# Two attention layers of a graph network on one Trainium2 core: adds and sums issued singly, one index copy a block, no idle products

## The chip, the cores and the metric

One core of a Trainium2 chip runs the whole program. Its engines work side by side, each in the order of its own instruction stream: TensorE (PE, matrix products; PEld is its loading of weights), VectorE (DVE), ScalarE (ACT), GpSimd (POOL, which here issues the gathers) and SyncE (SP, which issues plain transfers). They wait for each other through semaphores. The metric is device time in microseconds (us), the median of several runs.

## What is computed

A graph of 3125 nodes and 53125 edges (25000 drawn edges, both ways, and one loop a node) goes through four layers, each with a residual. The change concerns the second and the third, both of the attention kind; `src` and `dst` are the ends of an edge, `c` below is `dst`.

```python
# second layer (l1): dot-product attention, 8 heads of 32
sim = jnp.einsum('hed,hed->eh', q[:, c, :], k[:, r, :]) * scale
m = jax.ops.segment_max(sim, c, num_segments=bs)
p = jnp.exp(sim - m[c])
s = jax.ops.segment_sum(p, c, num_segments=bs)
out_e = (p / s[c]).T[..., None] * v[:, r, :]
agg = segment_sum(out_e over edges, by c);  x = x + agg @ Wo.T + bo
# third layer (l2): additive attention
logits = leaky_relu(a_src[src] + a_dst[dst], 0.2)
ex = jnp.exp(logits - seg_max[dst]);  alpha = ex / denom[dst]
out = segment_sum(xl[src] * alpha[:, :, None], dst);  then layer norm
```

## The kernel before

The edges are sorted by one end and padded into chunks of 128, so that the edges of a chunk belong to nodes of one 128-row tile of nodes. `attend_phase` is called twice, as `l1` (`dots`, scores by products of query and key rows, 264 columns of sums) and as `l2` (`keep_largest`, scores by adding two parts, 272 columns). Four chunks (`G`) are a group, four groups a block (`SB` = 16 chunks), and there are 28 blocks (`NS`). For each block the kernel

- gathers the rows of the source nodes, one indirect transfer a chunk (L1111, GpSimd), into a ring of eight slots of a group each, that is two blocks; a slot may be filled again when its old group has been weighed (`s_values`);
- fetches the rows of the query side by a product with a 0/1 matrix (L1226 in l1, L1229 in l2, TensorE) and makes scores on VectorE, `score_first` (L1331; L1335 and L1338 in l2) and `score_second` (L1346; L1350);
- stages the scores (L1201, ScalarE), transposes them (L1264, TensorE) and finds the running maxima of each node with two scans (L1354, VectorE), two small scans over the ends of the 16 chunks, and two scans again with what is carried in; TensorE transposes the ends (L1279), the carries (L1288 to L1290) and the maxima (L1297) in between;
- subtracts the maxima (L1443), takes the exponentials (L1184, ScalarE), scales the first tile of sums by what the maximum has grown (L1452, L1455), and weighs the gathered rows, `weigh` (L1377), a group at a time;
- sums the weighed rows of each chunk by a product with a 0/1 matrix into one PSUM bank (L1257, `sum_up`) and adds the bank into the tile of sums in SBUF (L1370, `add`). Neighbouring chunks may belong to the same tile, so each add waits for the one before (`s_added`), and each sum for the add that frees its bank (`BACK`, how many adds back; there are three banks in l1 and four in l2).

The order is written out by hand in one `period` function per engine, called once a block with `old` (the block that is weighed and summed), `new` (the next, which is scored) and `after` (the one behind it). Before the change VectorE adds groups 0, 1 and 2 of `old` as runs of four near the end of its period, each run between two weighings or score steps, and group 3 at the start of the following period, one add between the first two scans and three in a run behind them. TensorE sums whole groups in the same order, with the query rows between. Ahead of groups 0, 2 and 3 it multiplies an identity matrix 14, 10 and 10 times (L1251, `IDLE_TURNS`) into a bank that the sum overwrites. ScalarE copies the gather's indices in four copies a block, a group each (L1119, `name_ahead`).

## Time and profile before

| | us |
|---|---|
| median of 3 runs (4477.8 to 4481.1) | 4479.01 |
| the profiled execution | 4476.55 |
| its span, first to last instruction | 4474.8 |
| ahead of l1 (0 to 1572.9 of the span) | 1572.9 |
| l1 (1572.9 to 2401.0) | 828.1 |
| projections and norm between the two (2401.0 to 2544.0) | 143.0 |
| l2 (2544.0 to 3226.0) | 682.0 |
| norm, message layer and update behind them | 1248.8 |

The five stretches are windows of the profiled span. "Busy" is the time in which an engine worked; idle time is put down to what ended it, the releaser, which is inferred from semaphore events: where an instruction waited for several, the last by the profile is named. "Issue" is time in which the engine waited for nothing that the profile shows. The granted clock is 1.00 at 2.4 GHz and 0.50 at 1.2 GHz. In a row with a count over 1 the duration is that of the whole run of equal instructions. In a row of busy time by stretch the columns are: the stretch, its length, busy us and instructions of PE, PEld, DVE, ACT and POOL, the granted clock, the share of the DMA engines, GB/s.

### The profile page before, as it was taken

What the parts mean: (1) busy time and instruction counts of PE and PEld (TensorE: products, weight loads), DVE (VectorE), ACT (ScalarE), POOL (GpSimd) and SP (SyncE); (2) the same over time, 40 slices, a digit from 0 to 9 for tenths busy, and PEclk for the clock granted to TensorE, in tenths of its full rate; (3) what the DMA queues carried; (4) which work ended last, traced back from release to release, by engine and by line L of the source; (5) the groups of instructions that cost most, each with busy time, mean ns of one, the idle gap of its engine ahead of it and who ended that gap; (6) DMA issues with size and microseconds to landing.
All of it is one profiled execution on the core that took longest, in us unless ns stands there. A gap on an engine that the chain in (4) does not pass through costs nothing. (4 is left out here: it accounts for less than half of the span.)

```text
span 4474.8 us, 63352 instructions
## 1 busy us (share of the span) xinstructions
PE 2667.8 (60%) x10953; PEld 1674.0 (37%) x10999; DVE 2805.3 (63%) x5762; ACT 1880.8 (42%) x5248; POOL 2298.9 (51%) x2227
## 2 busy tenths in 40 slices
PE   0000000155556767777776367677538999999798
PEld 0000000133344445555553255555414444444365
DVE  7700000355555578888887677777776888888545
ACT  0122222133333145555551266666313777777421
POOL 0877777277775065556660177777301555555200
PEclk9999999977778989899998778788769999999899
DMA  4011113733333265555561244444323666666500
GB/s 126 6 7 7 7 7 13 86 103 105 103 103 71 77 194 168 164 167 169 169 157 41 77 119 117 116 118 116 51 73 122 176 176 175 175 175 175 166 0 29
DMA packets 342123, 470.54 MB, mean 105 GB/s; under 512 B 163843, under 2 KB 247616, under 8 KB 341930
## 3 DMA queue, kind: packets, MB, share of 16 engines
q0 software_dynamic: 127648, 356.11, 29.7%
q1 hardware_dynamic: 209777, 106.07, 10.2%
q10 hardware_dynamic: 4640, 7.73, 0.5%
q8 instruction: 19, 0.31, 0.0%
q14 instruction: 39, 0.32, 0.0%
HBM read 426.33 MB, written 43.22 MB: 105 GB/s over the span
## 5 line engine op out<-in xcount | busy, mean ns | idle before, releaser
L1823 POOL DMA_INDIRECT x_nodes<-dst_table,m_idx x440 | 416.8, 947 | 592.4 <-ACT m_idx L1831 299.6
L1111 POOL DMA_INDIRECT l_gathered<-value_key_table,l_idx x448 | 470.5, 1050 | 459.2 <-ACT l_idx L1119 329.1
L1111 POOL DMA_INDIRECT l_gathered<-xl_table,l_idx x448 | 454.8, 1015 | 378.3 <-ACT l_idx L1119 195.9
L384 POOL DMA_INDIRECT rec_b<-row_b,at_b x425 | 527.2, 1240 | 228.9 <-ACT row_b L373 119.7
L977 POOL DMA_INDIRECT l_gathered<-h_table,l_idx x440 | 417.5, 949 | 224.9 <-issue 112.5
L1543 PE MATMUL l_ps_sums<-l_values,l_is_lane 128*128 128x257 f32 x880 | 320.8, 527 | 326.4 <-ACT l_values L1519 326.4
L1370 DVE TENSOR_TENSOR sums<-sums,l_ps_sums 128x264 f32 (+1 forms) x896 | 384.8, 429 | 165.1 <-PE l_ps_sums L1257 92.3
L1925 PE MATMUL m_ps_sums<-x_nodes 128*128 128x512 f32 x880 | 467.2, 613 | 11.9 <-ACT x_nodes L1854 4.3
L1912 PE MATMUL m_ps_hidden<-src_parts,m_lane_is 128*128 x880 | 417.6, 556 | 5.0 <-issue 3.6
L1543 PEld LDWEIGHTS l_ps_sums<-l_values,l_is_lane 128*128 128x128 f32 x880 | 218.8, 260 | 428.0 <-issue 296.2
L686 PE MATMUL ps_order_turn<-ident,lane_rows_f 110*128 110x110 f32 x4 | 1.0, 405 | 621.9 <-DVE lane_rows_f L706 621.9
L1992 DVE TENSOR_TENSOR x_nodes<-x_nodes,m_ps_hidden 128x512 f32<-128x512 f32 x440 | 302.2, 687 | 103.9 <-PE m_ps_hidden L1915 81.9
L1882 ACT ACTIVATE x_nodes<-x_nodes 128x512 f32<-128x512 f32 x440 | 277.6, 631 | 191.6 <-DVE x_nodes L1992 186.6
L451 DVE RECIPROCAL rstd<-dev 128x26 f32<-128x26 f32 x1 | 0.3, 316 | 549.4 <-ACT dev L376 549.4
L1567 DVE TENSOR_TENSOR sums<-sums,l_ps_sums 128x257 f32 x440 | 186.0, 423 | 239.1 <-PE l_ps_sums L1543 235.6
L372 ACT COPY at_b<-pos_b 125x1 int32 (+1 forms) x425 | 81.3, 191 | 578.8 <-DMA rec_b<-row_b,at_b 523.3
L1257 PE MATMUL l_ps_sums<-x_nodes 128*128 128x264 f32 x896 | 261.7, 417 | 88.7 <-DVE sums L1370 58.3
L1226 PE MATMUL l_ps_rows<-query,wvkq 128*128 x896 | 282.5, 465 | 42.0 <-DVE l_ps_scan L1470 23.6
L1974 DVE TENSOR_TENSOR sums<-sums,m_ps_sums 128x512 f32 x440 | 299.7, 681 | 5.1 <-PE m_ps_sums L1925 1.8
L1257 PE MATMUL l_ps_sums<-l_values,l_is_lane 128*128 128x272 f32 x896 | 273.6, 462 | 17.3 <-issue 13.2
L1226 PEld LDWEIGHTS l_ps_rows<-query,wvkq 128*128 128x128 f32 x896 | 196.0, 233 | 103.3 <-issue 72.7
L686 PEld LDWEIGHTS ps_order_turn<-ident,lane_rows_f 110*128 110x128 f32 x4 | 0.7, 217 | 622.0 <-DVE lane_rows_f L706 622.0
(321 smaller groups left out, 5986.4 us busy)
## 6 DMA issues: line engine op xcount, KB each, us to landing
l_lane_row<-lane_rows_a SPq DMA_DIRECT2D x224, 128.0 KB, 3.1
m_lane_row<-lane_rows SPq DMA_DIRECT2D x88, 160.0 KB, 3.9
l_gathered<-value_key_table,l_idx POOLq DMA_INDIRECT x448, 3.8
l_gathered<-xl_table,l_idx POOLq DMA_INDIRECT x448, 3.1
l_gathered<-h_table,l_idx POOLq DMA_INDIRECT x440, 2.7
x_nodes<-dst_table,m_idx POOLq DMA_INDIRECT x440, 4.0
rec_b<-row_b,at_b POOLq DMA_INDIRECT x425, 2.7
value_key_table<-p_slots SPq DMA_DIRECT2D x26, 256.0 KB, 2.0
```

Of the source, the lines that this page charges most:

```text
L384: pool.indirect_dma_start(k.rec_b, bass.IndirectOffsetOnAxis(at_b[:, j:j + 1], 0), row_b[:, j, :], None).then_inc(s_done[j], 16)
L977: pool.indirect_dma_start(gathered[:, u, j, :], None, table, bass.IndirectOffsetOnAxis(idx[:, u, j:j + 1], 0)).then_inc(s_landed[u], 16)
L1111: pool.indirect_dma_start(gathered[:, c, j, :], None, table, bass.IndirectOffsetOnAxis(idx[:, c, j:j + 1], 0))\
L1226: ins = nc.tensor.matmul(ps_rows[:, u, j, 0:part_w], lane_is[:, u, j, :], tile_ap(of_dst, tiles[j]), start=True, stop=True)
L1257: nc.tensor.matmul(ps_sums[:, BANK[q % 2][j], 0:sum_w], is_lane[:, q, j, :], values[:, q, j, :], start=True, stop=True).then_inc(s_sums, 1)
L1370: nc.vector.tensor_tensor(to, to, ps_sums[:, BANK[q % 2][j], 0:sum_w], ALU.add).then_inc(s_added, 1)
L1543: nc.tensor.matmul(ps_sums[:, G * u + j, 0:width], is_lane[:, u, j, :], values[:, u, j, :], start=True, stop=True).then_inc(s_sums, 1)
L1823: pool.indirect_dma_start(gathered[:, c, :], None, table, bass.IndirectOffsetOnAxis(idx[:, u, j:j + 1], 0))\
L1912: nc.tensor.matmul(ps_hidden[:, j, :], lane_is[:, u, j, :], parts[:, at(tile, 1), part, :].rearrange("p o d -> p (o d)"), start=(part == 0 ...
L1925: nc.tensor.matmul(ps_sums[:, m % 2, :], is_lane[:, m % ring, :], gathered[:, m % ring, :], start=True, stop=True).then_inc(s_ps_sums, 1)
L1974: nc.vector.tensor_tensor(to, to, ps_sums[:, m % 2, :], ALU.add).then_inc(s_sums, 1)
L1992: nc.vector.tensor_tensor(gathered[:, m % ring, :], gathered[:, m % ring, :], ps_hidden[:, j, :], ALU.add).then_inc(s_added, 1)
```

## The change

VectorE adds only group 0 of `old` in its own period, one add at a time: behind the second weighing, behind the third, between the two halves of the fourth score step, and behind it. Groups 1 to 3 move into the following period (`earlier`), there too one at a time: between scans, between the halves of score steps, between the small chained operations. TensorE issues single sums in the matching order between single query rows. The idle products go. `BACK` of the third chunk of an even group in l1 becomes 5. In l2 VectorE waits for all sums of the earlier block before it writes the largest scores into `values`. The tile numbers of a group are still read once a group. ScalarE copies the sixteen index columns of the block after next at once, at the start of its period.

```diff
-    BACK = ((2, 2, 3, 3), (3, 3, 3, 3)) if dots else ((4, 4, 4, 4), (4, 4, 4, 4))
-
-    IDLE_TURNS = (14, 0, 10, 10)
+    BACK = ((2, 2, 5, 3), (3, 3, 3, 3)) if dots else ((4, 4, 4, 4), (4, 4, 4, 4))
...
-                        pool.wait_ge(s_idx, g + 1)
+                        pool.wait_ge(s_idx, 2 * i + c // SG + 1)
...
-                def name_rows(g, slot):
-                    nc.scalar.copy(idx[:, slot, :], k.src_at[:, at(g * G, G)]).then_inc(s_idx, 1)
...
+                def name_rows(block):
+                    slots = idx[:, block.c:block.c + SG, :].rearrange("p q j -> p (q j)")
+                    if block.n >= 2:
+                        for c in range(block.c, block.c + SG):
+                            act.wait_ge(s_landed[c], 16 * G * block.a)
+                    nc.scalar.copy(slots, k.src_at[:, at(block.group(0) * G, SB)]).then_inc(s_idx, 1)
...
+                    if after:
+                        name_rows(after)
                     if new:
                         turned_lanes(new, 2)
-                        name_ahead(new, 0)
...
-                def sum_up(block, q):
+                def sum_up(block, q, *chunks):
...
-                    if IDLE_TURNS[q]:
-                        bank_is_free(0)
-                        for n in range(IDLE_TURNS[q]):
-                            nc.tensor.matmul(ps_sums[:, BANK[q % 2][0], 0:P], k.ident_b[:, :], k.ident_b[:, :], start=True,
-                                             stop=True)
-                    pe.wait_ge(s_lane, g + 1)
-                    pe.wait_ge(s_values, g + 1)
-                    for j in range(G):
-                        bank_is_free(j)
...
+                    rows = rows_of_query(new, 1) if new else no_rows
+                    sums_of(earlier, 1, 3)
                     if old:
                         pe.wait_ge(s_local, s + 1)
                         nc.tensor.transpose(back[:, :, 0:SB], line[:, 0:1], k.ident[:, :])
                         nc.tensor.transpose(ahead[:, :, 1:], line[:, P - 1:P], k.ident[:, :]).then_inc(s_ends, 1)
...
+                    row_of(rows, 0, 1)
+                    sums_of(earlier, 2, 0)
+                    row_of(rows, 2)
+                    sums_of(earlier, 2, 1, 2)
+                    row_of(rows, 3)
+                    rows = rows_of_query(new, 2) if new else no_rows
+                    sums_of(earlier, 2, 3)
+                    sums_of(earlier, 3, 0)
+                    row_of(rows, 0)
+                    sums_of(earlier, 3, 1)
...
+                    row_of(rows, 1, 2, 3)
+                    sums_of(earlier, 3, 2, 3)
+                    rows = rows_of_query(new, 3) if new else no_rows
+                    row_of(rows, 0, 1)
...
+                    row_of(rows, 2, 3)
+                    rows = rows_of_query(after, 0) if after else no_rows
+                    sums_of(old, 0, 0, 1, 2)
+                    row_of(rows, 0, 1)
+                    sums_of(old, 0, 3)
+                    row_of(rows, 2)
+                    sums_of(old, 1, 0)
+                    row_of(rows, 3)
+                    sums_of(old, 1, 1, 2)
                     if new:
                         turn_scores(new)
...
+                    tiles_next(earlier, 1)
...
                     chain.then(scan(run, before, ps_x, -BIG, there))
-                    if earlier:
-                        add(earlier, 3, 0, tiles[0])
+                    sums_of(earlier, 1, 0)
                     chain.wait()
                     scan(line, behind, run, -BIG, from_end).then_inc(s_local, 1)
-                    if earlier:
-                        for j in range(1, G):
-                            add(earlier, 3, j, tiles[j])
+                    sums_of(earlier, 1, 1)
                     if new:
                         score_first(new, 0)
+                    sums_of(earlier, 1, 2)
+                    if new:
                         score_second(new, 0)
+                    sums_of(earlier, 1, 3)
+                    tiles_next(earlier, 2)
...
+                    chain.then(scan(in_row(pass_back), in_row(passes_back), in_row(back), -BIG, from_end))
+                    sums_of(earlier, 2, 0)
+                    chain.wait()
+                    chain.then(scan(in_row(pass_on), in_row(passes), in_row(ahead), -BIG, there))
+                    sums_of(earlier, 2, 1)
+                    chain.wait()
...
+                    sums_of(earlier, 2, 2)
+                    chain.wait()
...
                         score_first(new, 1)
+                    sums_of(earlier, 2, 3)
+                    tiles_next(earlier, 3)
+                    if new:
                         score_second(new, 1)
+                    sums_of(earlier, 3, 0)
...
+                    sums_of(earlier, 3, 1)
                     dve.wait_ge(s_less, 2 * s + 1)
-                    chain(scan(run, before, ps_x, carried[:, 0:1], there))
+                    chain.then(scan(run, before, ps_x, carried[:, 0:1], there))
+                    sums_of(earlier, 3, 2)
...
+                        sums_of(earlier, 3, 3)
...
                         score_first(new, 2)
+                    tiles_next(old, 0)
                     dve.wait_ge(s_turned_back, s + 1)
                     if keep_largest:
+                        if earlier:
+                            dve.wait_ge(s_sums, SB * s)
...
                     weigh(old, 0)
+                    dve.wait_ge(s_scaled, s + 1)
                     weigh(old, 1)
-                    add_group(old, 0, tiles)
+                    sums_of(old, 0, 0)
                     weigh(old, 2)
-                    add_group(old, 1, tiles_of(old, 1))
+                    sums_of(old, 0, 1)
                     if new:
                         score_first(new, 3)
+                    sums_of(old, 0, 2)
+                    if new:
                         score_second(new, 3)
+                    sums_of(old, 0, 3)
                     weigh(old, 3)
-                    add_group(old, 2, tiles_of(old, 2))
```

## Rows read from the trace of the kernel before

**Rows 1.** Busy time by stretch: l1's 27 block intervals, then l2's; engine columns as below

```profile
1599.50:2366.30 766.80, 584.57 (x2836) 409.87 (x2837) 647.67 (x1100) 392.57 (x1084) 450.31 (x427) 0.91 0.59 164
...
2566.70:3195.10 628.40, 437.06 (x2436) 319.60 (x2436) 477.38 (x1260) 391.26 (x1078) 437.64 (x430) 0.79 0.47 115
```

**Rows 2.** Instructions of line L1264 in l1: ns min/median/max, first and last start

```profile
L1264 PE MATMUL l_ps_scan<-ident,x_nodes x28: 272/273/328, 1599.5 to 2366.5; 128*128 128x128 f32 x28
```

**Rows 3.** Timeline of VectorE, one block of l1: start us, us, line, operation, [idle before]

```profile
1968.48 0.42 DVE L1354 TENSOR_TENSOR_SCAN wvkq<-wvkq,l_ps_scan 128x128 f32<-128x128 f32 x1 [0.22 <-issue]
...
1970.73 0.43 DVE L1370 TENSOR_TENSOR sums<-sums,l_ps_sums 128x264 f32 x1 [0.21 <-DVE sums L1370]
...
1971.07 1.21 DVE L1331 TENSOR_TENSOR l_products<-l_gathered,l_ps_rows 128x1024 f32<-128x1024 f32 x1
...
1979.48 1.22 DVE L1331 TENSOR_TENSOR l_products<-l_gathered,l_ps_rows 128x1024 f32<-128x1024 f32 x1 [0.85 <-PE l_ps_rows L1226]
...
1982.47 2.36 DVE L1377 TENSOR_TENSOR x_nodes<-l_gathered,x_nodes 128x1024 f32<-128x1024 f32 x2
...
1984.75 0.42 DVE L1370 TENSOR_TENSOR sums<-sums,l_ps_sums 128x264 f32 x1
...
1985.38 0.43 DVE L1370 TENSOR_TENSOR sums<-sums,l_ps_sums 128x264 f32 x1 [0.21 <-PE l_ps_sums L1257]
...
1987.01 1.22 DVE L1377 TENSOR_TENSOR x_nodes<-l_gathered,x_nodes 128x1024 f32<-128x1024 f32 x1
...
1997.13 0.42 DVE L1354 TENSOR_TENSOR_SCAN wvkq<-wvkq,l_ps_scan 128x128 f32<-128x128 f32 x1 [0.76 <-issue]
```

**Rows 4.** Who waited for whom in l1's 27 blocks: us in total, times, longest

```profile
DVE l_products L1331 <- PE l_ps_rows L1226: 22.3, 23, 1.6
...
DVE wvkq L1354 <- issue: 11.7, 25, 0.8
```

**Rows 5.** Timeline of GpSimd, the same block of l1

```profile
1984.58 1.07 POOL L1111 DMA_INDIRECT l_gathered<-value_key_table,l_idx  x1 [6.51 <-ACT l_idx L1119]
...
1987.20 1.84 POOL L1111 DMA_INDIRECT l_gathered<-value_key_table,l_idx  x1 [0.30 <-issue]
```

**Rows 6.** Timeline of ScalarE, the same block of l1

```profile
1984.34 0.18 ACT L1119 COPY l_idx<-src_at 128x4 int32 x1
```

**Rows 7.** Timeline of GpSimd, one block of l2

```profile
2968.85 0.95 POOL L1111 DMA_INDIRECT l_gathered<-xl_table,l_idx  x1 [0.30 <-issue]
...
2976.00 1.07 POOL L1111 DMA_INDIRECT l_gathered<-xl_table,l_idx  x1 [1.20 <-DVE l_values L1377]
```

**Rows 8.** Gathers, from issue to landing: in l1's stretch, then in l2's

```profile
DMA to landing us min/median/max: 3.4/3.7/7.9
...
DMA to landing us min/median/max: 2.7/3.1/5.4
```

**Rows 9.** Timeline of VectorE, the same block of l2

```profile
2972.05 0.26 DVE L1335 TENSOR_REDUCE wvkq<-l_ps_rows 128x32 f32<-128x96 f32 x1 [0.88 <-DMA l_gathered<-xl_table,l_idx]
...
2973.82 1.30 DVE L1377 TENSOR_TENSOR l_values<-l_gathered,l_values 128x1024 f32<-128x1024 f32 x1
```

**Rows 10.** Timeline of TensorE, the block of l1 of rows 3

```profile
1975.13 0.37 PE L1288 MATMUL l_ps_scan<-wvkq,x_nodes 1*128 1x8 f32 x2 [2.84 <-DVE wvkq L1421]
...
1975.98 3.46 PE L1226 MATMUL l_ps_rows<-query,wvkq 128*128 x8 [0.35 <-issue]
...
1981.43 0.94 PE L1251 MATMUL l_ps_sums<-ident_b 128*128 128x128 bf16 x14
...
1983.80 4.06 PE L1257 MATMUL l_ps_sums<-x_nodes 128*128 128x264 f32 x14 [1.42 <-ACT x_nodes L1140]
...
1989.41 1.99 PE L1226 MATMUL l_ps_rows<-query,wvkq 128*128 x8
...
1994.50 0.71 PE L1257 MATMUL l_ps_sums<-x_nodes 128*128 128x264 f32 x2 [1.15 <-DVE sums L1370]
```

**Rows 11.** Busy time by stretch: 1 us of that block

```profile
1977.00:1978.00 1.00, 1.00 (x4) 0.72 (x4) 0.96 (x3) 0.97 (x3) 0.88 (x1) 0.50 0.71 236
```

More of the change, by code:

```diff
@@ L1173, in period @@
                         turned_lanes(new, 3)
-                        name_ahead(new, 1)
                     if old:
@@ L1205, in period @@
                             .then_inc(s_flags, 1)
-                for g in range(SG):
-                    name_rows(g, g)
+                name_rows(Block16(0, 0, 0))
                 for q in range(2):
@@ L1269, in period, with sums_of, row_of, no_rows @@
                     s = old.s if old else 0
+                    earlier = None
                     if old and old.n:
-                        sum_up(held[0] if old.v else Block16(old.a - 1, 1, 2), 3)
+                        earlier = held[0] if old.v else Block16(old.a - 1, 1, 2)
                     held[0] = old
-                    if new:
-                        row = rows_of_query(new, 1)
-                        row(0)
-                        row(1)
+                    def sums_of(block, q, *chunks):
+                        if block:
+                            sum_up(block, q, *chunks)
+                    def row_of(rows, *chunks):
+                        for j in chunks:
+                            rows(j)
+                    def no_rows(j):
+                        pass
+                    rows = rows_of_query(new, 1) if new else no_rows
+                    sums_of(earlier, 1, 3)
                     if old:
@@ L1315, in _ @@
                 periods(pe, period)
-                sum_up(Block16(NS // 2 - 1, 1, 2), 3)
+                last = Block16(NS // 2 - 1, 1, 2)
+                sum_up(last, 1, 3)
+                sum_up(last, 2, *range(G))
+                sum_up(last, 3, *range(G))
             @block.vector
@@ L1370, in add @@
                     nc.vector.tensor_tensor(to, to, ps_sums[:, BANK[q % 2][j], 0:sum_w], ALU.add).then_inc(s_added, 1)
-                def add_group(block, q, tiles):
-                    for j in range(G):
-                        add(block, q, j, tiles[j])
                 def weigh(block, q):
@@ L1396, in period, with tiles_next, sums_of @@
                     held[0] = old
-                    if earlier:
-                        tiles = tiles_of(earlier, 3)
+                    tiles = [None]
+                    def tiles_next(block, q):
+                        if block:
+                            tiles[0] = tiles_of(block, q)
+                    def sums_of(block, q, j):
+                        if block:
+                            add(block, q, j, tiles[0][j])
+                    tiles_next(earlier, 1)
                     dve.wait_ge(s_x, s + 1)
@@ L1416, in period @@
                         dve.wait_ge(s_carries, s)
[L1417 to L1418 removed]
+                    chain.then(scan(in_row(pass_back), in_row(passes_back), in_row(back), -BIG, from_end))
[4 more added lines that the diff above has]
+                    chain.wait()
                     dve.sem_inc(s_passed, 1)
[L1420 removed]
+                    chain.then(nc.vector.tensor_tensor(gap[:, :], ahead[:, :, 0], pass_back[:, :, 0], ALU.subtract))
+                    sums_of(earlier, 2, 2)
+                    chain.wait()
                     nc.vector.tensor_scalar(less[:, :], gap[:, :], 0.0, k.goes_on[:, at(s, 1)], ALU.min,
@@ L1473, in _ @@
                 last = Block16(NS // 2 - 1, 1, 2)
-                add_group(last, 3, tiles_of(last, 3))
+                for q in range(1, SG):
+                    tiles = tiles_of(last, q)
+                    for j in range(G):
+                        add(last, q, j, tiles[j])
 @phase
```

45 lines of the change are left out of this document (11 added, 34 removed).

## The prediction

> **What bounds the kernel now.** I read the busy time by stretch first, because the change touches only the two attention layers [rows 1]. Layer l1 spends 766.8 us on the 27 block intervals between its first and last transposition of scores, layer l2 628.4 us; the transposition comes once a block, 28 times in l1 [rows 2], so a block takes 28.40 us in l1 and 23.27 us in l2. VectorE is busy for 24.0 and 17.7 us of these, TensorE for 21.6 and 16.2, ScalarE for 14.5 in both, and GpSimd records 16.7 and 16.2.
>
> Next comes the timeline of VectorE over one block of l1, from first scan to first scan [rows 3]. Adds into the sums that follow each other start 0.63 to 0.64 us apart: each is 0.43 long, then comes an idle 0.21, put down sometimes to the add before, sometimes to TensorE's product. But behind the last add of a run other work starts only 0.34 us after it, before the add has ended. So a run of four costs 2.26 us (1984.75 to 1987.01), and the engine stands still for about half of that. There are three such runs a block, and a fourth with one add already between two scans: 2.59 us to the first score step, of which two scans at 0.33 are not adds, so 1.93. VectorE also waits 22.3/27 = 0.83 us a block for TensorE's query rows ahead of the third score step, and 11.7/27 = 0.43 ahead of the first scan [rows 3, 4].
>
> Last comes GpSimd, which looks half idle and is not. A gather is 0.95 us with 0.30 of issue between, 1.25 from start to start, so the sixteen of a block need 20.0 us. In l1 GpSimd waited once a block, here 6.51 us [rows 5]. The page puts that down to ScalarE's index copy, but this gather's indices were copied two copies earlier; the copy that ended at 1984.52 is of a later group [rows 6]. What it waited for is the first weighing, done at about 1983.65 [rows 3], which frees the slot: a gather for the block after next starts 0.9 us after it. In l2 the same wait carries the right name [rows 7]. So there is a ring: first weighing, twelve gathers, landing, third score step, subtraction of the maxima, exponentials, first weighing of the next block.
>
> **The change part by part.** *Adds set singly.* Sixteen adds cost 3 x 2.26 + 1.93 = 8.7 us a block in l1. Set singly, each costs 0.34 at most, 5.4 in all; seven stand where VectorE would otherwise wait for its own result (between the chained small scans, between the halves of a score step), where 0.1 to 0.25 of them is free. I take 4.7. The 0.83 us for query rows goes too, since three adds now stand in front of that step, and the 0.43 ahead of the first scan is prepared under the last weighing. VectorE's own chain in l1 becomes 28.40 - (8.7 - 4.7) - 0.83 - 0.43 = 23.1, or 22.7 if the saving reaches the 0.28 an add that the seven places allow; I use 22.7 as the floor. In l2 it falls to about 17.6, as there its whole busy time is 17.7 [rows 1].
>
> *What is late next: the gathers.* The ring in l1: 0.9 from weighing to gather, eleven starts of 1.25 (13.75), the extra time of gathers that meet a weighing, landing at the median of 3.7 [rows 8], then from third score step to the end of the first weighing, 1979.48 to 1983.65, 4.2, where no add is put in. On the extra: the gather at 1987.20 took 1.84 and ended 0.81 after the weighing at 1987.01 did [rows 3, 5]. In the new order the three weighings after the first start at once, one add later (0.33), and after the fourth score step; with every gather that meets one ending 0.8 after it, I get 0.1 + 0.3 + 0.6 = 1.0. Sum 23.55, so 23.6: above VectorE's 22.7, so the ring sets l1. In l2: 0.9 + 13.75 + 0.95 + landing + 3.0. The trace has one steady block in which VectorE did wait for a gather, and both last terms come from it: twelfth gather at 2968.85, score step at 2972.05, so 3.2; that step to the end of the weighing, about 2975.1, so 3.0; the next gather at 2976.00, 0.9 later [rows 7, 9]. Sum 21.8, 4 us above VectorE's 17.6. Bounds: from the shortest landings, 3.4 and 2.7 [rows 8], to 0.8 over the medians, an estimate since the last of four counts: 23.3 to 24.4 and 21.3 to 22.5; GpSimd's bare floor is 20.0 plus 0.95.
>
> The Trainium skill (SBUF — State Buffer, the shared port pair) says that a VectorE instruction with two SBUF inputs holds up only GpSimd work that reads SBUF, and infers that descriptor making isn't held. Rows 5 show a gather held by a weighing; by the page the ring of l1 would be 1.0 shorter.
>
> *Sums issued one by one, no idle products.* The 34 products a block (fourteen took 0.94 us) fill stretches in which TensorE then waits anyway: after the fourteen it still idled 1.42 us [rows 10]. Taking them out costs and gives nothing directly. What they may hold up is the clock. In l1 TensorE idled 2.84 us ahead of 1975.13, and then the granted clock was at 0.50, the level of 1.2 GHz, while four query rows took 3.46 us instead of 1.99: 1.5 us of work lost [rows 10, 11]. L1's mean of 0.91 [rows 1] says that this is no single case. That gap is filled now by sums. A new one opens ahead of the first sum: the transposed maxima and two rows done, TensorE waits for the first weighing, 2.4 to 2.5 us by the order above. Between 1.42 (no fall) and 2.84 (a fall), nearer to the latter: I let the clock fall in two blocks of three, for one or two such stretches (2.25 us in the mean), of which the wait for gathers, 23.6 less 22.7, and the cover below absorb about 1.1. That is 0.8 a block, so l1 comes to 24.4. In l2 VectorE has 4 us to spare and I charge nothing. The Trainium skill (TensorE: Matmul & The Clock Gate, Part 1) says that the clock is held down by default and that activity releases it, a rule against removing idle products; rows 10 and 11 agree.
>
> *Waits added.* In l1 TensorE's seventh sum of a block now waits for the add behind the fourth score step, and the transposition of scores, for which the next scan waits, is queued behind it. From that add's start: 0.43, the sum 0.71 [rows 10], the transposition 0.27 [rows 2], 1.4 with hand-overs; cover is an add and the last weighing, 0.33 + 1.13. Hidden at the full clock, 0.6 short at half (in the 0.8 above). In l2 VectorE's copy of the largest waits for all earlier sums; the subtraction and ScalarE's exponentials are queued behind, but these sums stand ahead of the transposition it waits for anyway: nothing.
>
> *One index copy a block.* Three copies of 0.18 go from ScalarE, which has 14 us to spare. The one left waits for gathers two blocks old; queued behind are the lanes for the query rows, which lose nothing. GpSimd gets indices earlier and uses none of it: it waits for slots.
>
> Sum: l1 (28.40 - 24.4) x 27 = 108, l2 (23.27 - 21.8) x 27 = 40; first and last blocks keep their count of adds, so nothing there. The profiled execution took 4476.55 us (span 4474.8), 2.5 under the median of 4479.01: 4476.55 - 148 + 2.5 = 4331 us.
>
> **The rivals.** *VectorE's order alone sets l1, and GpSimd's floor l2*: landing at the low end and gathers not held, 22.7 and 20.9. Saves 154 + 64: 4261 us. For it: the shortest landings; against: 1.84 at a weighing. Chance 0.12.
>
> *The clock gives it back*: it falls in every block for two stretches, 3.0 lost and 0.5 absorbed, l1 26.1; in l2 the tail is late by 1.0, 22.8. Saves 62 + 13: 4404. For it: l1 falls after 2.84 us today; against: TensorE is denser afterwards. Chance 0.17.
>
> *Nothing gained on VectorE*: the 0.21 is the engine emptying, not the hand-over, and comes back behind whatever stands next; 4479. Against: other work starts 0.34 after an add of 0.43 [rows 3]. Chance 0.04. This is what the Trainium skill states (VectorE: DVE Perf Modes, The DRAIN you can't avoid): the next op starts when the pipe is empty, and a semaphore after each costs nothing extra. The trace disagrees.
>
> *Slower: TensorE stays at 1.2 GHz.* At that level four query rows take 3.46 instead of 1.99 [rows 10]. Sixteen rows at 0.87, sixteen sums at 0.95 (seven took 4.06 at 1983.80, waits included, so 0.58, and 1.0 by the same ratio), 2 for transpositions and 1.5 of waiting for the weighing make 32.6 in l1; in l2 its 16.2 less 2.3 of products, at a mean clock of 0.79 [rows 1], are 22.0 at half, with 2.4 of waiting for the weighing 24.4. Costs 113 + 30: 4622. It decides once TensorE runs low for about three quarters of an l1 block. Against: at 1989.41 in the same block four rows take 1.99 again [rows 10], so a dense stretch brings the clock back. Chance 0.07.
>
> **How the numbers follow.** The forecast keeps 0.60. Faster by over 0.2% (9 us, about what a measurement of this kernel can tell from none): 0.60 + 0.12 + 0.17 = 0.89; same 0.04; slower 0.07. The range reaches from just above the first rival to just under the second, 4265 to 4400, and leaves out the last two and about a tenth.
>
> **What would show it.** Right: adds without idle time before them; a block of 24.4 and 21.8 between transpositions; VectorE waiting for gathers at its score steps, in l2 above all; GpSimd's wait for the weighing down to 2 to 3 in l1 and under 1.5 in l2; a lower clock behind the first sum. Wrong: l1 at 22.7 with no wait for gathers (landing or extra too high); l2 under 20.9 (the pitch isn't a floor); adds that wait for TensorE (the order of sums is late); a clock under 0.7 in l1.

## The result, and the profile of the kernel after

The kernel after takes 4350.85 us (median of 4 runs, 4350.82 to 4352.04) beside 4480.06 us before (4477.8 to 4483.56): a ratio of 0.971, 95% interval 0.970 to 0.973. The forecast was 4331, with 4265 to 4400 as its range. The profiled execution has a span of 4349.1 us, 125.7 less than before. The stretches from first to last transposition of scores answer to [rows 1] (columns as there; l1, then l2):

```profile
1603.10:2266.50 663.40, 494.52 (x1918) 364.92 (x1919) 604.91 (x1094) 390.48 (x997) 432.23 (x427) 0.91 0.67 190
...
2467.40:3072.70 605.30, 392.40 (x1517) 250.33 (x1518) 448.30 (x1256) 380.86 (x998) 450.39 (x430) 0.75 0.51 119
```

Divided by 27, a block takes 24.57 us in l1 (28.40 before) and 22.42 in l2 (23.27 before): 103 us came from l1 and 23 from l2, 126 together, which is the whole difference of the two profiled executions. L1's mean clock is the same 0.91, l2's fell from 0.79 to 0.75.

The timeline of VectorE in one block of l1 answers to [rows 3] (start us, us, line, operation, [idle before]):

```profile
1899.05 1.22 DVE L1335 TENSOR_TENSOR l_products<-l_gathered,l_ps_rows 128x1024 f32<-128x1024 f32 x1 [0.34 <-DMA l_gathered<-value_key_table,l_idx]
1900.19 0.42 DVE L1374 TENSOR_TENSOR sums<-sums,l_ps_sums 128x264 f32 x1
1900.53 1.21 DVE L1350 TENSOR_REDUCE x_nodes<-l_products 128x32 f32<-128x1024 f32 x1
...
1907.16 0.42 DVE L1374 TENSOR_TENSOR sums<-sums,l_ps_sums 128x264 f32 x1
1907.49 0.16 DVE L1449 COPY wvkq<-l_ps_scan 128x10 f32<-128x10 f32 x1
...
1912.59 2.35 DVE L1377 TENSOR_TENSOR x_nodes<-l_gathered,x_nodes 128x1024 f32<-128x1024 f32 x2
...
1922.71 1.22 DVE L1335 TENSOR_TENSOR l_products<-l_gathered,l_ps_rows 128x1024 f32<-128x1024 f32 x1 [0.33 <-DMA l_gathered<-value_key_table,l_idx]
...
1933.54 1.22 DVE L1335 TENSOR_TENSOR l_products<-l_gathered,l_ps_rows 128x1024 f32<-128x1024 f32 x1
...
1936.41 2.35 DVE L1377 TENSOR_TENSOR x_nodes<-l_gathered,x_nodes 128x1024 f32<-128x1024 f32 x2
```

An add now costs VectorE 0.33 to 0.34 us (1900.19 to 1900.53, 1907.16 to 1907.49), in place of 0.63 to 0.64, and no row of these shows idle time ahead of an add. What is new are waits for gathers ahead of score steps. Who waited for whom (us in total, times, longest): three waits of VectorE in l1 in the kernel before, then in the kernel after two of VectorE and one of GpSimd in l1, and one of each in l2:

```profile
DVE sums L1370 <- PE l_ps_sums L1257: 34.4, 156, 1.1
DVE sums L1370 <- DVE sums L1370: 30.9, 139, 0.6
DVE l_products L1331 <- DMA l_gathered<-value_key_table,l_idx: 5.2, 3, 2.5
...
DVE sums L1374 <- PE l_ps_sums L1239: 7.0, 18, 0.7
...
DVE l_products L1335 <- DMA l_gathered<-value_key_table,l_idx: 38.0, 56, 3.5
...
POOL l_gathered L1109 <- DVE x_nodes L1377: 92.6, 26, 5.5
...
DVE wvkq L1339 <- DMA l_gathered<-xl_table,l_idx: 80.1, 46, 3.7
...
POOL l_gathered L1109 <- DVE l_values L1377: 14.8, 14, 1.4
```

On VectorE l1's 3.83 us a block went like this: 2.2 less waiting ahead of adds (65.3 us became 7.0), 0.8 less waiting for query rows (22.3 became 0.2) and 1.6 less busy time (647.67 became 604.91), against 1.2 more waiting for gathers (5.2 became 38.0). The rest are small waits, among them the one ahead of the first scan.

The timeline of GpSimd, first in the same block of l1 (compare [rows 5]), then in a block of l2 (compare [rows 7]):

```profile
1914.70 1.06 POOL L1109 DMA_INDIRECT l_gathered<-value_key_table,l_idx  x1 [2.97 <-DVE x_nodes L1377]
...
1918.79 0.94 POOL L1109 DMA_INDIRECT l_gathered<-value_key_table,l_idx  x1 [0.30 <-issue]
...
2704.45 1.90 POOL L1109 DMA_INDIRECT l_gathered<-xl_table,l_idx  x1 [0.30 <-issue]
2706.65 0.94 POOL L1109 DMA_INDIRECT l_gathered<-xl_table,l_idx  x1 [0.30 <-issue]
2707.90 1.57 POOL L1109 DMA_INDIRECT l_gathered<-xl_table,l_idx  x1 [0.30 <-issue]
...
2711.03 1.52 POOL L1109 DMA_INDIRECT l_gathered<-xl_table,l_idx  x1 [0.30 <-issue]
```

In l1 GpSimd still waits for the first weighing, 92.6/27 = 3.4 us a block. In l2 it waits 14.8/27 = 0.55 us a block: it is nearly full. Last, TensorE in that block of l1 (compare [rows 10, 11]): the timeline, and two stretches of 1 us behind it:

```profile
1914.05 2.09 PE L1239 MATMUL l_ps_sums<-x_nodes 128*128 128x264 f32 x6 [3.44 <-DVE x_nodes L1377]
1915.93 1.91 PE L1215 MATMUL l_ps_rows<-query,wvkq 128*128 x4
...
1916.00:1917.00 1.00, 1.00 (x4) 0.81 (x3) 1.00 (x3) 1.00 (x2) 0.94 (x1) 0.50 0.65 125
...
1919.00:1920.00 1.00, 1.00 (x6) 0.86 (x5) 1.00 (x3) 0.61 (x3) 0.73 (x1) 1.00 0.82 179
```

TensorE idles 3.44 us ahead of the block's first sum. It starts the sums at the full clock (1.00 from 1914 to 1915), runs at 0.50, the level of 1.2 GHz, from 1915 to about 1918.4 (0.79 in the mean of 1918 to 1919), and is back at 2.4 GHz from 1919 on.

### The profile page after: what moved, and what is told of

The parts are those of the page before. It is cut to its first block and busy times, and to the rows that moved or that the text cites. A ratio compares the mean times of both kernels' runs of the same rounds, so it can differ in the third digit from the quotient of the medians.

```text
span 4349.1 us, 59299 instructions
## 1 busy us (share of the span) xinstructions
PE 2541.4 (58%) x9049; PEld 1560.8 (36%) x9095; DVE 2738.9 (63%) x5762; ACT 1868.5 (43%) x5072; POOL 2294.1 (53%) x2227
## 3 DMA queue, kind: packets, MB, share of 16 engines
q1 hardware_dynamic: 209777, 106.07, 10.6%
## 5 line engine op out<-in xcount | busy, mean ns | idle before, releaser
L1109 POOL DMA_INDIRECT l_gathered<-value_key_table,l_idx x448 | 452.7, 1011 | 379.8 <-ACT l_idx L1121 156.4
L1109 POOL DMA_INDIRECT l_gathered<-xl_table,l_idx x448 | 467.7, 1044 | 341.4 <-ACT l_idx L1121 192.2
L1239 PE MATMUL l_ps_sums<-l_values,l_is_lane 128*128 128x272 f32 x896 | 357.5, 540 | 142.0 <-DVE l_values L1377 87.9
L1239 PE MATMUL l_ps_sums<-x_nodes 128*128 128x264 f32 x896 | 294.0, 446 | 169.8 <-DVE x_nodes L1377 91.9
L1577 PEld LDWEIGHTS l_ps_sums<-l_values,l_is_lane 128*128 128x128 f32 x880 | 220.3, 262 | 427.8 <-issue 306.0
L1215 PE MATMUL l_ps_rows<-query,wvkq 128*128 x896 | 270.8, 422 | 29.1 <-DVE l_ps_scan L1501 23.6
L1239 PEld LDWEIGHTS l_ps_sums<-l_values,l_is_lane 128*128 128x128 f32 x896 | 193.7, 250 | 225.2 <-issue 119.1
L1239 PEld LDWEIGHTS l_ps_sums<-x_nodes 128*128 128x128 f32 x896 | 179.8, 213 | 247.1 <-issue 105.6
```

What stands on the lines that cost most here:

```text
L1109: pool.indirect_dma_start(gathered[:, c, j, :], None, table, bass.IndirectOffsetOnAxis(idx[:, c, j:j + 1], 0))\
L1239: nc.tensor.matmul(ps_sums[:, BANK[q % 2][j], 0:sum_w], is_lane[:, q, j, :], values[:, q, j, :], start=True, stop=True).then_inc(s_sums, 1)
L1577: nc.tensor.matmul(ps_sums[:, G * u + j, 0:width], is_lane[:, u, j, :], values[:, u, j, :], start=True, stop=True).then_inc(s_sums, 1)
```

## The experiments

Each block below is the stretch between the first and the last transposition of scores, divided by 27, in one profiled execution; the times are medians. For e3 and e6 the profiled execution is the slowest of its runs (4340.09 and 4481.10 us).

| kernel | time us | ratio to before (95%) | l1 block | l2 block | clock l1, l2 |
|---|---|---|---|---|---|
| before | 4480.06 | | 28.40 | 23.27 | 0.91, 0.79 |
| after | 4350.85 | 0.970 to 0.973 | 24.57 | 22.42 | 0.91, 0.75 |
| e1 no products | 4484.04 | 1.000 to 1.002 | 28.06 | 23.68 | 0.92, 0.74 |
| e2 one copy | 4483.45 | 0.999 to 1.001 | 28.43 | 23.34 | 0.91, 0.78 |
| e3 products back | 4333.33 | 0.965 to 0.968 | 24.34 | 22.16 | 0.93, 0.78 |
| e4 twelve gathers | 4239.39 | 0.944 to 0.947 | 23.56 | 19.41 | 0.87, 0.81 |
| e5 weights in PSUM | 4319.44 | 0.962 to 0.965 | 24.57 | 21.28 | 0.91, 0.78 |
| e6 run of four | 4469.92 | 0.996 to 0.998 | 27.66 | 24.00 | 0.88, 0.66 |
| e7 all three | 4298.78 | 0.958 to 0.961 | 23.74 | 21.26 | 0.95, 0.84 |
| e8 run ahead | 4352.64 | 0.970 to 0.973 | 24.68 | 22.29 | 0.91, 0.76 |

**e1, the idle products alone taken out of the kernel before.**

```
-    IDLE_TURNS = (14, 0, 10, 10)
+    IDLE_TURNS = (0, 0, 0, 0)
```

> The kernel before with one part of the change alone: the 34 idle products a block are gone, adds, sums and index copies stay as they were. Theory (the products do no more than hold TensorE's clock up): without the fourteen, TensorE idles about 2.4 us ahead of the first sum (0.94 of products and the 1.42 behind them), and the clock falls there in some blocks; l1's mean granted clock goes from 0.91 to 0.85 or less, and with VectorE waiting for the sums in runs of adds the block grows from 28.4 by 0.3 to 1.0 us, so 4488 to 4530 us. Rival (ballast: the clock falls at other gaps whatever the products do): the mean clock stays within 0.02 of 0.91 and the time within 9 us of 4480. Second rival (the products themselves hold up sums, so taking them out is a part of the gain): under 4471.

Measured: 4484.04 us, a ratio of 1.0009 (1.0000 to 1.0018). The two layers moved against each other:

```profile
1603.10:2360.80 757.70, 535.53 (x1928) 354.17 (x1929) 647.59 (x1100) 392.48 (x1084) 447.57 (x427) 0.92 0.58 166
...
2562.20:3201.50 639.30, 402.85 (x1527) 256.16 (x1527) 478.83 (x1260) 391.15 (x1078) 425.90 (x430) 0.74 0.46 113
```

L1 got 0.34 us a block shorter with no lower clock, l2 0.41 longer with the clock down from 0.79 to 0.74. The theory falls for l1 and holds in kind for l2; the time is the rival's. Taken alone, out of the kernel before, this part of the change is worth nothing.

**e2, one index copy a block alone, in the kernel before** (name_rows and GpSimd's wait for indices as in the change's diff, all else as before).

> The kernel before with another part of the change alone: one index copy a block in place of four, issued ahead of the query rows' lanes. Theory (GpSimd waits for slots that the weighing frees, not for indices; ScalarE has 14 us to spare a block): GpSimd's wait of 6 to 7 us a block in l1 stays, now put down to VectorE's weighing, and the time is within 9 us of 4480. Rival (the page of before is right that the copy releases the gathers): the wait shrinks and the time falls under 4465. Second rival (the copy's wait for gathers two blocks old holds up ScalarE's lanes): over 4489.

Measured: 1.000 (0.999 to 1.001). GpSimd's wait in l1 stays, 175.6 us in place of 173.9, and now carries VectorE's name:

```profile
POOL l_gathered L1111 <- DVE x_nodes L1368: 175.6, 26, 10.0
```

So the page's "ACT" in [rows 5] named the wrong engine, as was argued from [rows 6]. With e1 and e2 worth nothing, the gain is left to the order of adds and sums and the waits that go with it. No run sets the adds singly without also moving groups 1 to 3 into the following period, so what each of the two is worth stays open.

**e3, idle products put back into the kernel after**, where TensorE waits for the first weighing.

```
     rows = rows_of_query(after, 0) if after else no_rows
+    if old:
+        if old.n:
+            pe.wait_ge(s_added, G * old.group(0) - BACK[0][0] + 1)
+        for n in range(28):
+            nc.tensor.matmul(ps_sums[:, BANK[0][0], 0:P], k.ident_b[:, :], k.ident_b[:, :],
+                             start=True, stop=True)
     sums_of(old, 0, 0, 1, 2)
```

> The kernel after with 28 idle products put back ahead of the first sum of a block, in both layers, where TensorE idles 3.4 us in l1 waiting for the first weighing. 28 at 0.067 are 1.9 us at the full clock, so some 1.5 us of idle is left; a gap of 1.42 in the kernel before showed no fall. Theory (the fall of the clock behind that gap makes the first sums late, and the block of l1 pays 0.5 to 0.8 us for it): the 0.50 stretch behind the first sum goes, l1's mean clock rises from 0.91 to 0.95 or more, the block falls from 24.57 to 23.8 to 24.1, so 4330 to 4340 us. Rival (the gathers set l1, the sums behind the fall are hidden): the clock rises and the time stays within 9 us of 4351. Second rival (the products push the query rows and sums late): over 4360.

Measured: 4333.33 us, 0.9665 (0.9652 to 0.9679), 0.4% faster than the kernel after (4328.88 to 4340.09 beside 4350.82 to 4352.04). In the block of l1 around 1911 the products fill 1.73 us, 1.82 of idle is left, and the first sum runs at the full clock. But the clock falls later, where the sums wait for adds:

```profile
1910.57 1.57 PE L1239 MATMUL l_ps_sums<-x_nodes 128*128 128x264 f32 x6 [1.82 <-ACT x_nodes L1132]
...
1916.41 0.71 PE L1239 MATMUL l_ps_sums<-x_nodes 128*128 128x264 f32 x2 [0.75 <-DVE sums L1380]
...
1918.20 1.25 PE L1239 MATMUL l_ps_sums<-x_nodes 128*128 128x264 f32 x2 [0.97 <-DVE sums L1380]
...
1911.00:1912.00 1.00, 1.00 (x7) 0.84 (x6) 1.00 (x3) 1.00 (x4) 0.64 (x1) 1.00 0.04 11
...
1919.00:1920.00 1.00, 1.00 (x5) 0.68 (x3) 0.68 (x1) 0.97 (x4) 0.70 (x2) 0.50 0.89 223
```

So l1's clock rose to 0.93 only and its block lost 0.23 of the 0.5 to 0.8 expected; l2, for which nothing had been counted, lost 0.26, with GpSimd's wait for weighings down from 14.8 to 6.3 us. The total is in the expected range, the division between the layers isn't. Both shares are those of the slowest execution; by the medians the two layers together gave back 17.5 us, 0.65 a pair of blocks in place of 0.49.

**e4, twelve gathers a block in the kernel after** (the last slot of each group is set to zero once, ahead of the loop).

```
-                        for j in range(G):
+                        for j in range(G - 1):
                             pool.indirect_dma_start(gathered[:, c, j, :], None, table,
...
-                    dve.wait_ge(s_landed[c], 16 * G * (block.a + 1))
+                    dve.wait_ge(s_landed[c], 16 * (G - 1) * (block.a + 1))
...
+                nc.vector.memset(gathered[:, :, G - 1, :], 0.0)
```

> The kernel after with twelve gathers a block in place of sixteen in both attention layers: the fourth slot of each group of rows is set to zero once and never gathered, so a quarter of the neighbours' rows is left out of the attention sums. All else, scores, weighings, sums and adds, is issued as before. Theory (gathers set both layers: in l2 GpSimd has no pause left at 16 x 1.25 plus about 2.2 of gathers held by weighings, in l1 the ring from weighing to weighing): l2 falls from 22.4 to VectorE's own order, 17.6 to 19, and l1 from 24.57 to 22.7 to 23.3, the sum of VectorE's order and what the clock costs; 54 fewer us in l1 at most, 90 to 130 fewer in l2, so about 4190 to 4230. Rival (in l1 VectorE and TensorE set the block, not the gathers): l1 stays within 0.3 of 24.57, so 4225 to 4265. Second rival (the landing or TensorE sets l2 too): over 4300.

Measured: 4239.39 us, 9 above the theory's range, l1 0.26 and l2 0.41 above theirs. The time lies in the first rival's range, but l1 fell by 1.01, not by under 0.3: the theory's kind holds, with floors too low. VectorE's waits in l1:

```profile
DVE wvkq L1358 <- PE l_ps_scan L1246: 19.1, 23, 0.9
DVE sums L1374 <- PE l_ps_sums L1239: 8.9, 23, 0.4
DVE l_products L1335 <- DMA l_gathered<-value_key_table,l_idx: 1.7, 2, 1.2
```

The wait for gathers is gone in l1 (in l2 14.9 us of 80.1 are left). What is left of l1's 23.56 us is VectorE's own work, 599.65/27 = 22.2, 1.0 of waiting for TensorE, whose clock was lower here (0.87), and 0.3 of smaller waits. So a quarter of the gathers cost 1.0 us a block of l1 and 3.0 of l2 in the kernel after; in l1 a second bound stands close below them, VectorE with its waits for TensorE.

**e5, the weighings of l2 read their weights from PSUM**, in the kernel after.

```
+            ps_weights = ps_ends[:, 0:P].rearrange("p (q j h) -> p q j h", q=SG, j=G)
...
+                            nc.scalar.activation(ps_weights, scores[:, old.v, :, :].rearrange("p (q j) h -> p q j h", q=SG),
+                                                 ACT.Exp, scale=scale).then_inc(s_weight_ps, 1)
...
-                        values[:, q, :, D:D + H].unsqueeze(3).to_broadcast([P, G, H, C]),
+                        (values[:, q, :, D:D + H] if dots else ps_weights[:, q, :, :]).unsqueeze(3).to_broadcast([P, G, H, C]),
...
-                    dve.wait_ge(s_weight, s + 1)
+                    dve.wait_ge(s_weight if dots else s_weight_ps, s + 1)
```

> The kernel after; in l2 ScalarE writes the exponentials a second time, into unused columns of PSUM, and the four weighings of a block read them from there, so that a weighing has one SBUF input (the gathered rows) in place of two. L1 is untouched. In the kernel after, GpSimd sets l2: 16 gathers at 0.95 and 0.30 are 20.0 us, and 1.55 a block are added by gathers that meet a weighing (450.4 us of busy time for 430 gathers; at 0.95 they would be 408.5). Theory (what holds a gather is the weighing's second SBUF input): the gathers that meet a weighing fall from 1.5 to 2.0 us to about 1.0, l2's block from 22.4 to 20.6 to 21.4, so 4302 to 4324 us. Rival (any such weighing of SBUF rows into SBUF holds a gather, wherever the weights stand): busy time of the gathers as before, time within 9 us of 4351. Second rival (the second exponentials of 0.3 and slower weighings lengthen VectorE's order, and that sets l2): over 4360.

Measured: 4319.44 us, 0.9636 (0.9623 to 0.9649). GpSimd's gathers in l2's stretch (busy us, mean ns | idle before), in the kernel after and in e5, and e5's block intervals as a stretch:

```profile
L1109 POOL DMA_INDIRECT l_gathered<-xl_table,l_idx x430 | 450.7, 1048 | 144.0 <-issue 129.2 <-DVE l_values L1377 14.8
...
L1112 POOL DMA_INDIRECT l_gathered<-xl_table,l_idx x430 | 408.7, 950 | 154.6 <-issue 119.8 <-DVE l_values L1383 34.8
...
2467.30:3041.80 574.50, 369.65 (x1516) 231.81 (x1517) 448.22 (x1256) 386.03 (x1025) 408.45 (x430) 0.78 0.52 125
```

The mean gather went from 1048 to 950 ns, the longest from 1.99 to 1.10 us. The weighings themselves did not change: 1216 ns in place of 1221. So it is the weighing's second SBUF input that holds a gather, and it cost l2 1.1 us a block: of the 1.56 taken off the gathers, 0.4 came back as idle time of GpSimd (144.0 us to 154.6). The Trainium skill (SBUF — State Buffer, Who interferes with whom) states that a VectorE instruction with at most one SBUF input, outside the 2-port modes, does not contend with GpSimd, with which this run agrees (950 ns). Of one with two SBUF inputs the section says that it contends with a GpSimd instruction that reads SBUF, and infers that descriptor making isn't held. These gathers were held (1048), but they take their row numbers from a tile in SBUF (`idx`), so the run doesn't tell which of the two it meets; the prediction reckoned by the second.

**e6, one run of four adds put back into the kernel after**, behind the second score step.

```
-                    sums_of(earlier, 2, 0)
                     chain.wait()
...
-                    sums_of(earlier, 2, 1)
                     chain.wait()
...
-                    sums_of(earlier, 2, 2)
                     chain.wait()
...
                         score_first(new, 1)
-                    sums_of(earlier, 2, 3)
+                    for j in range(G):
+                        sums_of(earlier, 2, j)
```

> The kernel after with the four adds of one group (the third) set in a run again, between the halves of the second score step, in place of singly between the small scans. A run of four cost 2.26 us in the kernel before, four set singly 1.1 to 1.4, and the small scans lose their filler, 0.1 to 0.25 each at three places: VectorE's order grows by 1.2 to 1.7 us a block. In the kernel after VectorE waits for gathers 1.4 us a block in l1 (38.0 us of 27 blocks) and 3.0 in l2 (80.1). Theory (the gathers set the pace, so what VectorE loses here comes off its waits): l2 stays within 0.3 of 22.4, l1 grows by 0.2 to 0.7 since not every block waits, VectorE's waits for gathers shrink by 1 us or more a block; 4353 to 4372 us. Rival (VectorE's order alone sets both): 1.2 to 1.7 in all 54 blocks, 4416 to 4443. Second rival (the pace of adds is nothing to VectorE wherever it stands): within 2 us of 4351 with the waits for gathers unchanged.

Measured: 4469.92 us, nearly the kernel before, and none of the three expectations. The run and two of the waits of l1 (the first is of VectorE, the second of TensorE):

```profile
1853.86 1.22 DVE L1335 TENSOR_TENSOR l_products<-l_gathered,l_ps_rows 128x1024 f32<-128x1024 f32 x1 [1.09 <-DMA l_gathered<-value_key_table,l_idx]
1855.00 0.42 DVE L1374 TENSOR_TENSOR sums<-sums,l_ps_sums 128x264 f32 x1
1855.63 0.43 DVE L1374 TENSOR_TENSOR sums<-sums,l_ps_sums 128x264 f32 x1 [0.21 <-DVE sums L1374]
...
DVE l_products L1335 <- DMA l_gathered<-value_key_table,l_idx: 40.6, 43, 3.2
...
PE l_ps_sums L1239 <- DVE sums L1374: 134.4, 121, 3.7
```

The adds of the run stand 0.63 apart again. But the waits for gathers didn't shrink (40.6 us beside 38.0), and l1 grew by 3.1 us a block, l2 by 1.6. VectorE's account in l1: 17 us more busy time, 29 more of waiting for sums, 12 for the carried values, 10 for its own adds, 6 for query rows. Three hand-overs of 0.21 in each run are 17 us of these, put down partly to the adds and partly to the sums, so that by this estimate about 1.3 us a block are the run's own length and about 1.5 are waits for TensorE. TensorE's own wait for adds doubled, from 64.8 to 134.4 us, since the order of sums follows the order of adds, and its clock was lower (0.88 and 0.66); how much of the waits is the clock's, no run separates. So the run costs more than its own length, and the theory that waits for gathers would pay for it falls.

**e8, the run ahead of the first score step**, in the kernel after: the second group's four adds, and no others.

```
-                    sums_of(earlier, 1, 0)
                     chain.wait()
                     scan(line, behind, run, -BIG, from_end).then_inc(s_local, 1)
-                    sums_of(earlier, 1, 1)
+                    for j in range(G):
+                        sums_of(earlier, 1, j)
                     if new:
                         score_first(new, 0)
-                    sums_of(earlier, 1, 2)
-                    if new:
                         score_second(new, 0)
-                    sums_of(earlier, 1, 3)
```

> The kernel after with another run of four adds: those of the second group are set in a run ahead of the first score step, in place of two between the first scans and two around the halves of that step. The run of the third group, behind the second score step, cost 3.1 us a block in l1 and 1.6 in l2, and VectorE's waits for gathers did not shrink. Theory (the ring is closed at the first score step: first weighing, four gathers, landing, first score step, and VectorE's order from there to the next first weighing, so that work behind that step lengthens the ring and work ahead of it is covered by the wait for gathers): VectorE reaches the first score step 1.8 us later, of which its wait there covers 0.9 in l1 and 2.1 in l2, and 0.4 of adds are gone from behind it; l1 grows by 0.2 to 0.8, l2 by -0.4 to 0.2, so 4345 to 4378 us. Rival (a run costs the same wherever it stands, because VectorE's and TensorE's orders set the block): 1.6 to 3.1 a block, 4437 to 4480. Between the two the waits decide: by the theory the wait for gathers at the first score step shrinks by half or more.

Measured: 4352.64 us, the time of the kernel after: l1 0.11 longer (under the 0.2 to 0.8 expected), l2 0.13 shorter. VectorE's waits, in l1 and in l2:

```profile
DVE l_products L1335 <- DMA l_gathered<-value_key_table,l_idx: 17.1, 21, 2.0
DVE sums L1374 <- DVE sums L1374: 11.1, 52, 0.2
...
DVE wvkq L1339 <- DMA l_gathered<-xl_table,l_idx: 48.8, 57, 3.7
```

Summed by score step along VectorE's timeline, the wait at the first step was 21.2 us in l1 (23 blocks) and 55.8 in l2 (26) in the kernel after. In e8 it is 4.6 and 8.2. In e6 it was 20.0 and 59.3; there, with three adds moved from ahead of the second step to behind it, the wait at the second step grew from 6.2 to 19.5 us in l1, and that at the third fell from 10.6 to 1.0. So this run of four was free ahead of the first score step, paid for by the wait there, and that of e6 was dear behind the second. That fits the ring: what stands between the step and the next first weighing delays the weighing, the weighing delays the gathers (GpSimd's wait for it in l1: 92.6 us in the kernel after, 169.8 in e6, 91.5 in e8), and the wait comes back in the next block. The two runs differ in more than their place, though: they are of different groups, with other PSUM banks, and TensorE's wait for adds in l1 rose to 68.9 us in e8 and to 134.4 in e6. So the ring is shown for the run's own length; what e6 cost beyond that came with waits for TensorE.

**e7, the products of e3, e5 in l2, and PSUM weights in l1 for the second to fourth group.** The edits are those of e3 and e5, and for l1 two places in PSUM: the second and third group's weights beside the scans, the fourth's beside a bank of sums, where TensorE writes nothing while they are read (waits that see to this are not shown):

```
+            ps_weights = ps_scan[:, 400:400 + 2 * G * H].rearrange("p (q j h) -> p q j h", q=2, j=G)
+            ps_last = ps_sums[:, 1, sum_w:sum_w + G * H].rearrange("p (j h) -> p j h", j=G)
...
+                            nc.scalar.activation(ps_weights, again[:, 1:3], ACT.Exp, scale=scale)
+                            nc.scalar.activation(ps_last, again[:, 3], ACT.Exp, scale=scale).then_inc(s_weight_ps, 1)
```

> The kernel after with the 28 idle products ahead of the first sum of a block (both layers) and with the weights of the weighings in PSUM: all four groups in l2, the second to fourth in l1 (the first stays in SBUF, GpSimd stands idle while it runs). Theory (two separate losses, gathers held by weighings and a fall of the clock): l1's gathers fall from a mean of 1.01 to 0.95 to 0.97 us, which is 0.6 to 1.0 a block, but VectorE and TensorE alone take about 23.6 there (the run with twelve gathers), so l1 goes from 24.34 with the products alone to 23.6 to 24.0; l2 stays at 21.2 or falls to 20.8, as GpSimd needs 20.0. Against 4351: l1 0.6 to 1.0 x 27, l2 1.1 to 1.6 x 27 give 4281 to 4305. Rival (the gains share one cover, l1 is set by VectorE's order as it stands): l1 within 0.2 of 24.34 and no more than the sum in l2, 4306 to 4320. Second rival (the second exponentials delay l1): over 4320.

Measured: 4298.78 us, 0.9596 (0.9583 to 0.9609): below the kernel before by 4% and below the kernel after by 52 us. Its stretches:

```profile
1601.70:2242.60 640.90, 512.23 (x2673) 386.38 (x2674) 599.13 (x1094) 397.49 (x1051) 404.14 (x427) 0.95 0.67 197
...
2443.60:3017.60 574.00, 434.94 (x2273) 286.29 (x2273) 450.15 (x1256) 385.73 (x1023) 408.38 (x430) 0.84 0.51 126
```

L1's 404.14 us of gathers are 0.946 each, the longest 1.11: none is held any more. L1 is 0.60 below e3. L2 is where e5 alone had brought it: with the gathers free, the products add nothing there.

## Why the prediction was right, and where it was not

*Adds set singly: right.* The pitch is 0.33 to 0.34, as the sum had it. (That VectorE stands still for about half of a run of four was misread: three idle stretches of 0.21 are 0.63 of its 2.26. The sum doesn't use it.) The floor of 22.7 for VectorE's own order in l1 was a little low: e4, where it hardly waits for gathers, has 22.2 us of work and 1.0 of waits for TensorE in a block of 23.56, as much as the ring of 23.6 that was to set l1. The Trainium skill (VectorE: DVE Perf Modes, The DRAIN you can't avoid) reports copies that took the same time with a semaphore after each as with one after the last. That doesn't carry over to these adds, each of which waits for the one before: they start 0.63 apart, other work 0.33 to 0.34 behind an add, which is why that rival (4479) did not come about. The same section lets an operation that isn't held start earlier, so the 0.34 isn't against the page, as the prediction has it.

*The gathers come next: right, mostly at another step.* I let the ring close at the third score step. In the block shown its length fits: twelve gathers after 1914.70, landing, third step at 1933.54 without a wait. But in this block the ring closes at the first score step: 0.94 from the first weighing's end (about 1913.76) to the gather at 1914.70, 4.09 to the fourth gather at 1918.79, 3.92 to the score step at 1922.71, 13.70 to the first weighing at 1936.41 and 1.17 for it, 23.82 us. I had estimated 23.6 for the third. Both rings are nearly equally long: in l1 21.2 of the 38.0 us of waiting for gathers fall to the first step, 6.2 to the second and 10.6 to the third, and in l2 more than two thirds to the first. So the size was right and the place was not the main one; e6 and e8 show that the place bears on what an edit costs.

*Gathers held by weighings in l2: mis-sized, the larger error.* I counted 0.95 us of extra time a block. Measured are 450.7 - 430 x 0.95 = 42.2 us, 1.56 a block. I had taken from [rows 7] that GpSimd stands still during the first weighing, as in l1. It doesn't when it is full: the first pair of weighings holds a gather too (1.90 at 2704.45). With 1.56 in place of 0.95 the forecast of 21.8 for l2 becomes 22.4, the measured value, and the sum 148 becomes 131, beside 126 measured. That it fits to the tenth is partly luck: e5 took the whole 1.56 away and gained 1.14, so the term isn't passed on in full. In l1 the same term was right: 432.9 - 427 x 0.95 = 27.2, 1.0 a block.

*The clock: right in kind; missed in l2, its size in l1 not shown.* The gap ahead of the first sum is 3.44 us where I had 2.4 to 2.5 (91.9 us in 25 blocks, a mean of 3.7), and the clock falls behind it. I charged 0.8 us a block to l1 and nothing to l2; e3 gave back 0.23 and 0.26. So l1's 24.57 beside my 24.4 is partly luck: of the 0.75 that its mean lies above the ring of the block shown, the products gave back 0.23. More comes from another term, the landing, which I took at its median (3.7 by [rows 8]; over the whole of l1's stretch it is 3.8 before and 3.9 after). Most block intervals of l1 lie between 23.6 and 24.6, but two take 27.4 and 27.5 and the last takes 29.1; together these three raise the mean by 0.4. In each of them VectorE waits long at the first score step:

```profile
1751.78 1.22 DVE L1335 TENSOR_TENSOR l_products<-l_gathered,l_ps_rows 128x1024 f32<-128x1024 f32 x1 [3.17 <-DMA l_gathered<-value_key_table,l_idx]
...
2020.85 1.22 DVE L1335 TENSOR_TENSOR l_products<-l_gathered,l_ps_rows 128x1024 f32<-128x1024 f32 x1 [3.15 <-DMA l_gathered<-value_key_table,l_idx]
...
2242.80 1.22 DVE L1335 TENSOR_TENSOR l_products<-l_gathered,l_ps_rows 128x1024 f32<-128x1024 f32 x1 [3.46 <-DMA l_gathered<-value_key_table,l_idx]
```

Each of these steps starts 6.9 to 7.1 us after the issue of its fourth gather (counted by its place, as one gather's record is missing in the first two), beside 3.92 in the block shown. Intervals 7, 18 and 27 are long in e3, e5, e7 and e8 as well; why their gathers land late, no run here isolates. What the clock costs in all stays open too: no run held it at 1.00 throughout.

*Idle products and index copy: nothing, as forecast* (e1, e2). That the products' absence costs nothing holds for the kernel before; in the kernel after they are worth 17.5 us. That this is so because the gap that they fill has grown is argued, not shown.

*Signs named in advance.* VectorE waits for gathers, in l2 above all: yes (38.0 and 80.1 us). GpSimd's wait under 1.5 in l2: yes (0.55); 2 to 3 in l1: no, 3.4. Adds that wait for TensorE, a sign of being wrong: less than before (7.0 us in l1 and 17.0 in l2, beside 34.4 and 51.5). A lower clock behind the first sum: yes. No sign of TensorE staying at 1.2 GHz (4622): at 1919 the full clock is back, 5 us after the gap.

## What to carry to other kernels

When a dependent run on one engine is pulled apart, ask which transfer was hidden behind it, and draw the ring from the buffer's release to its next use for every step that waits, not for the longest alone: here a run of adds ahead of the first wait was paid for by that wait, and a run behind the second cost more than its own length. Count the cost of a neighbour (here a weighing that holds a gather) for the state after the change, in which the idle engine is full. And a filler that is worth nothing in one order can be worth something in the next.

## What the runs showed of the hardware

- A gather of 128 rows takes GpSimd 0.95 us and 0.30 to the next, in both layers. One that meets a weighing (a VectorE product of 128x1024 with two fp32 SBUF inputs) takes up to 1.99; with the second input in PSUM the longest is 1.12 (e5, e7), and the weighing itself takes the same time (1.22).
- An add of 0.42 us that waits for the one before starts 0.63 to 0.64 us after it; other work starts 0.33 to 0.34 us after an add.
- TensorE fell to 1.2 GHz 1 us after an idle gap of 3.44 us, and in e3 behind gaps of 0.75 and 0.97 with little work between them; behind a gap of 1.82 that followed 28 products it did not.
